# Weighted sums of a group in one burst, three banks for row maxima, and new order tables, in a one-core transformer layer

### What does this kernel compute?

```python
mod = (silu(c) @ wmod).reshape(32, 6, 1, 256)        # sa, ca, ga, sb, cb, gb
h = layernorm(x) * (1 + ca) + sa
q, k, v = split(h @ w_qkv.T + b_qkv)                 # 16 heads of 16
p = softmax(q @ k.T / 4 - (i - j), causal)
x = x + ga * ((p @ v) @ w_out.T + b_out)
h = layernorm(x) * (1 + cb) + sb
p = softmax(h @ gate_W.T)
tpi = (p > 0.3)
cnt = sum(tpi == arange(8))
x = x + gb * (((h @ expert_W) * (cnt * p)).sum(experts) @ out_W.T)
```

### Which lines change?

- `weigh` makes a whole group in one go (28 products of four heads), and the result goes to bank 6 or 7, within the order of `BANK`. The bank it had is given to the row scores, which now have three: tile n goes to bank 3 + n and waits for the read of tile k-3.
- SP no longer loads `mod_a` and `mod_c`. ACT reads scale and shift in place in `modT`.
- The weighted sums and the reciprocals are loaded in one DMA each, row r of all 16 heads first and then row r+1. Partition and half of a head's row thus change, and `w_out` and the bias of v are reordered to match: two copies on DVE in the preparation, with PE's turns of `w_out` moved behind them.
- All five tables are new.

```diff
 PE_AT = {
+    0: [(0, "out", 0, -2), (3, "ta", 0, 1)],
+    1: [(0, "out", 1, -2)],
+    2: [(0, "ta", 1, 1), (0, "mt", 1, 0), (2, "pv", 3, -1)],
+    3: [(2, "qk", 0, 1), (2, "qk", 1, 1)],
+    4: [(0, "t2", 0, -2), (1, "t2", 1, -2), (3, "v", 0, 1)],
+    5: [],
+    6: [(0, "gate", 0, -2), (3, "mt", 2, 0)],
+    7: [(0, "pv", 0, 0), (3, "qk", 2, 1), (3, "moe", 0, -2)],
+    8: [],
+    9: [(0, "mt", 3, 0), (0, "qk", 3, 1), (3, "moe", 1, -2)],
+    10: [(3, "pv", 1, 0)],
+    11: [(3, "moe", 2, -2)],
+    12: [(3, "v", 1, 1)],
+    13: [(3, "moe", 3, -2), (3, "mt", 0, 1)],
+    14: [],
+    15: [(0, "pv", 2, 0)],
 }
 BANK = {
...
+        ("pv", 0): 0, ("pv", 1): 1, ("pv", 2): 0, ("pv", 3): 1}
 ACT_AT = {
+    1: [(0, "hf_a", 0, 1), (0, "hh_a", 0, 1), (2, "negm", 1, 0), (3, "hf_a", 1, 1)],
+    2: [(0, "hh_a", 1, 1), (2, "ou", 3, -1)],
+    3: [(1, "qk_hi", 0, 1), (2, "qk_hi", 1, 1), (3, "hf_c", 0, -2), (3, "hh_c", 0, -2)],
+    4: [(0, "hf_c", 1, -2), (0, "hh_c", 1, -2)],
+    6: [(0, "vst", 0, 1), (0, "negm", 2, 0)],
+    7: [(0, "gate_exp", 0, -2), (0, "ou", 0, 0), (2, "qk_hi", 2, 1), (3, "z0", 0, -2)],
+    8: [(3, "negm", 3, 0), (3, "qk_hi", 3, 1)],
+    9: [(3, "z0", 1, -2)],
+    10: [(3, "ou", 1, 0)],
+    12: [(0, "z0", 2, -2)],
+    13: [(0, "oh", 0, -1), (0, "vst", 1, 1), (3, "negm", 0, 1), (3, "oh", 1, -1)],
+    15: [(0, "z0", 3, -2), (0, "ou", 2, 0)],
 }
 DVE_AT = {
+    0: [(3, "ot", 1, -2)],
+    1: [(2, "bn_c", 0, -2), (2, "bn_c", 1, -2), (2, "bn_c", 2, -2), (2, "bn_c", 3, -2)],
+    2: [(2, "ag_c", 0, -2)],
+    3: [(1, "qk_lo", 0, 1), (2, "qk_lo", 1, 1)],
+    4: [(1, "invert", 0, -1), (1, "rmax", 2, 0)],
+    6: [(0, "gate_max", 0, -2), (3, "gate_rest", 0, -2)],
+    7: [(0, "bn_a", 0, 2), (2, "bn_a", 1, 2), (3, "rmax", 3, 0), (3, "qk_lo", 2, 1), (3, "zs", 0, -2),
+        (3, "bn_a", 2, 2)],
+    8: [(3, "bn_a", 3, 2)],
+    10: [(0, "qk_lo", 3, 1), (3, "zs", 1, -2)],
+    12: [(0, "zs", 2, -2), (3, "rmax", 0, 1)],
+    13: [(0, "ag_a", 0, 2)],
+    14: [(0, "ol", 0, -1), (3, "ol", 1, -1)],
+    15: [(0, "zs", 3, -2), (3, "ot", 0, -1), (3, "rmax", 1, 1)],
 }
 POOL_AT = {
+    0: [(0, "hl_a", 0, 2), (0, "hl_a", 1, 2), (0, "norm_c", 0, -1), (0, "xg", 0, 0), (0, "hl_c", 0, -1),
+        (0, "hl_c", 1, -1), (0, "spread", 3, 1), (0, "om", 0, 0), (0, "om", 1, 0), (0, "finish", 0, -1)],
+    1: [(0, "norm_a", 0, 3), (0, "spread", 0, 2), (0, "finish", 1, -1), (0, "x1", 0, 0)],
+    2: [(0, "spread", 1, 2)],
+    3: [(0, "x1", 1, 0)],
+    5: [(0, "spread", 2, 2)],
 }
 SP_AT = {
+    0: [(0, "store_qk", 0, 2), (0, "store_qk", 1, 2), (0, "load_a", 0, 3), (0, "load_stack", 0, 2),
+        (0, "load_aug", 2, 1), (0, "load_stack", 1, 2), (0, "store_ou", 0, 1), (0, "store_qk", 2, 2),
+        (0, "load_aug", 3, 1), (0, "load_rz", 0, 0), (0, "store_qk", 3, 2)],
+    1: [(0, "load_stack", 2, 2), (0, "store_ou", 1, 1), (0, "load_aug", 0, 2), (0, "store_ou", 2, 1),
+        (0, "load_stack", 3, 2), (0, "load_gb", 0, 0), (0, "store_res", 0, -1), (0, "load_ga", 0, 1),
+        (0, "store_ou", 3, 1), (0, "load_aug", 1, 2)],
+    2: [(0, "load_z", 0, 1), (0, "load_o", 0, 1)],
+    3: [(0, "load_c", 0, 2), (0, "store_rz", 0, 1)],
 }
...
+        wo_p = oc[:, 0, :].rearrange("p (k d) -> p k d", k=DC)
...
-                sp.dma_start(mod_a[:], modT[:, b, 0:4]).then_inc(s["moda_loaded"], 16)
...
-            def load_o(b, c):
+            def load_o(b, _):
...
-                src = ou_d.rearrange("(c h r) t -> c h r t", c=DC, r=32)[c, :, 0:HD, :]
+                src = ou_d.rearrange("(h r) t -> r h t", r=32)[0:HD]
...
-                src = rz_d[8 * c:8 * c + 8, :].rearrange("h (o t) -> h o t", o=1).broadcast_to([8, HD, S])
+                src = rz_d.rearrange("(o h) t -> o h t", o=1).broadcast_to([HD, H, S])
...
+            pe.wait_ge(s["set_dve"], WO_P)
+            for c in range(DC):
+                for k in range(DC):
+                    x_ = turn(12 + c * 2 + k, wo_p[:, k, c * P:(c + 1) * P])
...
-                bank = ps[:, MX + (3 * pos + n) % 2, :]
+                bank = ps[:, MX + n, :]
...
-                    wait(pe, "mx_read", bm * 48 + 3 * pos + n - 1)
+                    wait(pe, "mx_read", bm * 48 + 3 * pos + n - 2)
...
+            def weigh(b, g):
+
+                dst = to("pv", g, b)
+                wait(pe, "exp_done", b * 48 + 12 * (g + 1))
+                wait(pe, "va_ready", b * 4 + g + 1)
+                for kt in range(QT):
+                    w = (QT - 1 - kt) * P
                     for j in range(4):
                         h = 4 * g + j
+                        x_ = mm(dst[32 * j:32 * j + 32, kt * P:(kt + 1) * P], va[:, kt, h, :],
+                                prob[:, h % 8, kt * P:(kt + 1) * P], start=(kt == 0), stop=(kt == QT - 1))
+                    if w:
+                        for j in range(4):
+                            h = 4 * g + j
+                            mm(dst[32 * j:32 * j + 32, (kt + 1) * P:S], va[:, kt, h, :],
+                               prob[:, h % 8, PCOL[kt]:PCOL[kt] + w], start=False, stop=False)
                 x_.then_inc(s["pv_done"], 1)
...
+            for u in range(DC):
+                step(v.tensor_copy(wo_p[:, u, :].rearrange("p (c r a) -> p c r a", c=DC, r=HD),
+                                   wo_nat[:, u, :].rearrange("p (a c r) -> p c r a", c=DC, r=HD)))
```

More of the change, by code:

```diff
@@ L281, in build @@
         READ = {"ta": ("hha_ready", 2), "qk": ("qk_lo", 4), "mt": ("nm_ready", 4), "t2": ("hhc_ready", 2),
-                "gate": ("gate_step", 8), "moe": ("zs_ready", 4), "v": ("v_evicted", 2), "out": ("ot_ready", 2)}
+                "gate": ("gate_step", 8), "moe": ("zs_ready", 4), "v": ("v_evicted", 2), "out": ("ot_ready", 2),
+                "pv": ("ou_ready", 4)}
         def live(b):
@@ L301, in play @@
                     part(i, t, place)
[L303 to L310, removed]
+        SIDE = [(t, name, n, off) for t in range(SLOTS) for at, name, n, off in sorted(PE_AT.get(t, []), key=lambda x: x[0])]
         def before(name, n, b):
@@ L415, in store_ou @@
                 wait(sp, "ou_ready", b * 4 + g + 1)
-                for c in range(DC):
-                    wait(sp, f"oc_loaded{c}", b * 16)
+                wait(sp, "oc_loaded", b * 16)
                 wait(sp, "zc_loaded", b * 16)
@@ L669, in both @@
                         row_score(bm, pos, hm, n, m)
-            def weigh(b, g, kt):
-                if kt == 0:
-                    wait(pe, "exp_done", b * 48 + 12 * (g + 1))
-                    wait(pe, "va_ready", b * 4 + g + 1)
-                    wait(pe, "ou_ready", b * 4 + g)
-                for j in range(4):
-                    h = 4 * g + j
-                    x_ = mm(ps[32 * j:32 * j + 32, PVB, kt * P:(kt + 1) * P], va[:, kt, h, :],
-                            prob[:, h % 8, kt * P:(kt + 1) * P], start=(kt == 0), stop=(kt == LAST[g] == QT - 1))
-                if kt < QT - 1:
+            def weigh(b, g):
[4 more added lines that the diff above has]
+                    w = (QT - 1 - kt) * P
                     for j in range(4):
                         h = 4 * g + j
-                        w = (QT - 1 - kt) * P
-                        x_ = mm(ps[32 * j:32 * j + 32, PVB, (kt + 1) * P:S], va[:, kt, h, :],
-                                prob[:, h % 8, PCOL[kt]:PCOL[kt] + w], start=False, stop=(kt == LAST[g]))
+                        x_ = mm(dst[32 * j:32 * j + 32, kt * P:(kt + 1) * P], va[:, kt, h, :],
[5 more added lines that the diff above has]
+                               prob[:, h % 8, PCOL[kt]:PCOL[kt] + w], start=False, stop=False)
                 x_.then_inc(s["pv_done"], 1)
-            steps = dict(ta=ta, t2=t2, qk=qk, v=v_, mt=mt, out=out_, gate=gate, moe=moe)
+            steps = dict(ta=ta, t2=t2, qk=qk, v=v_, mt=mt, out=out_, gate=gate, moe=moe, pv=weigh)
             def one(i):
@@ L764, in sums_out @@
             def sums_out(b, g):
-                wait(act, "pv_done", b * 16 + 4 * g + 4)
+                wait(act, "pv_done", b * 4 + g + 1)
                 if g == 0:
                     wait(act, "ou_stored", b * 64)
-                nc.scalar.activation(ou[:, g, :], ps[:, PVB, :], ACT.Copy).then_inc(s["ou_ready"], 1)
+                nc.scalar.activation(ou[:, g, :], ps[:, MISC + BANK["pv", g], :], ACT.Copy).then_inc(s["ou_ready"], 1)
             def gate_exp(b, _):
@@ L790, in one @@
                     play(i, t, ACT_AT, steps, lambda i, t, n: live(i) and exp(i, t, n))
-            hf_a_, hh_a_ = turned("ta", "ta_ready", mod_a, "moda_loaded", hf_a, hh_a, "hfa_ready", "hha_ready", "hla_ready",
+            hf_a_, hh_a_ = turned("ta", "ta_ready", 0, hf_a, hh_a, "hfa_ready", "hha_ready", "hla_ready",
                                   [("v_ready", 2), ("qk_ready", 4)])
-            hf_c_, hh_c_ = turned("t2", "t2_ready", mod_c, "modc_loaded", hf_c, hh_c, "hfc_ready", "hhc_ready", "hlc_ready",
```

(1 more changed line is left out.)

102 lines of the change are left out of this document (27 added, 75 removed), and 18 rows, old and new, of tables (ACT_AT, DVE_AT, PE_AT).

### What does the profiler show before the change?

The page is one execution under the profiler, slowest core; times in us unless marked ns, Lnnn a source line. Parts: engine busy times, 40 slices in busy tenths (PEclk is TensorE's granted clock), DMA queues, the critical chain, the costliest instruction groups (busy, mean ns, idle before and its releaser), DMA issues.

```text
span 1729.1 us, 56545 instructions
## 1 busy us (share of the span) xinstructions
PE 1572.8 (91%) x21456; PEld 908.7 (53%) x21456; DVE 1339.0 (77%) x3072; ACT 1179.7 (68%) x2466; POOL 804.2 (47%) x871
## 2 busy tenths in 40 slices
PE   5789999999999999999999999999999999999984
PEld 4355555555555555555555555555555554555542
DVE  4677888888878887888788888888887887788733
ACT  1277777777767777777777776777777767777652
POOL 1113444555544455554445555444555544455345
PEclk8699999999999999999999999999999999999986
DMA  3234445544444544444554444445544345544421
GB/s 119 86 114 141 150 159 171 156 130 145 130 137 159 158 153 141 139 129 150 159 162 150 140 145 122 151 159 163 152 137 144 119 155 159 156 131 140 129 90 51
DMA packets 212052, 241.23 MB, mean 140 GB/s; under 512 B 33246, under 2 KB 158118, under 8 KB 211782
## 3 DMA queue, kind: packets, MB, share of 16 engines
q1 hardware_dynamic: 211788, 237.62, 43.9%
HBM read 135.06 MB, written 101.81 MB: 137 GB/s over the span
## 4 chain that ended last, share of the span: by engine, by line
PE 49%; DMA 16%; SPq 13%; ACT 9%; DVE 6%; issue 6%; POOL 2%; POOLq 0%; ACTq 0%; DVEq 0%
PE ps L534 19%; PE ps L633 9%; ACT prob L714 6%; DMA zc<-ou_d 5%; PE ps L628 5%; PE ps L679 5%; PE ps L685 5%; DMA qs<-negm 4%; DMA ou_d<-ou 3%; SPq L404 3%; SPq L411 3%; SPq L403 3%; DVE mxp L906 3%; PE ps L648 2%; ACT hh_a L730 2%
## 5 line engine op out<-in xcount | busy, mean ns | idle before, releaser
L906 DVE TENSOR_REDUCE mxp<-ps 128x4 f32<-128x512 f32 (+1 forms) x1536 | 869.9, 597 | 266.7 <-PE ps L648 257.6
L714 ACT ACTIVATE prob<-ps 128x512 f32<-128x512 f32 (+1 forms) x1536 | 760.1, 527 | 257.5 <-PE ps L633 251.1
L633 PE MATMUL ps<-qs,kz 50*128 50x128 f16 (+2 forms) x3584 | 467.5, 241 | 27.0 <-DVE mxp L906 22.9
L648 PE MATMUL ps<-kz,qs 49*128 49x128 f16 (+1 forms) x4096 | 475.0, 233 | 2.3 <-DVE mxp L906 2.3
L633 PEld LDWEIGHTS ps<-qs,kz 50*128 50x128 f16 x3584 | 261.7, 94 | 243.7 <-ACT prob L714 139.5
L648 PEld LDWEIGHTS ps<-kz,qs 49*128 49x128 f16 x4096 | 275.3, 95 | 9.6 <-DVE mxp L906 4.9
L628 PE MATMUL ps<-mk 64*128 64x256 bf16 x1024 | 199.1, 274 | 72.3 <-DMA qs<-negm 42.4
L685 PE MATMUL ps<-prob,va 128*32 128x384 f32 (+2 forms) x3072 | 238.6, 383 | 0.0
L644 PE MATMUL ps<-mk 64*128 64x256 bf16 x1024 | 201.7, 277 | 6.0 <-DMA kz<-qk_d 4.5
L679 PE MATMUL ps<-prob,va 128*32 128x128 f32 x4096 | 204.9, 284 | 0.0
L1041 POOL TENSOR_TENSOR om<-oc,rz 128x512 f32<-128x512 f32 x64 | 81.4, 1271 | 212.6 <-DMA rz<-rz_d 204.2
(11 more groups left out here) (116 smaller groups left out, 2915.2 us busy)
## 6 DMA issues: line engine op xcount, KB each, us to landing
qk_d<-qk_st SPq DMA_DIRECT2D x128, 256.0 KB, 2.4
ou_d<-ou SPq DMA_DIRECT2D x128, 256.0 KB, 2.2
qs<-qk_d SPq DMA_DIRECT2D x256, 96.0 KB, 2.9
kz<-qk_d SPq DMA_DIRECT2D x256, 96.0 KB, 3.0
xa<-in_L_attn_x SPq DMA_DIRECT2D x32, 512.0 KB, 3.8
qk_d<-qk_st SPq DMA_DIRECT2D x128, 128.0 KB, 3.1
xc<-in_L_attn_x SPq DMA_DIRECT2D x32, 512.0 KB, 4.0
oc<-ou_d SPq DMA_DIRECT2D x64, 256.0 KB
```

What stands on the lines that cost most here:

```text
L633: x_ = mm(bank[:, col:col + w * P], kz[rows, h // 2, kt * P:(kt + 1) * P], qs[rows, h // 2, qt * P:(qt + w) * P], start=(n > 0), stop=(n > ...
L648: x_ = mm(bank[:, col * P:(col + w) * P], qs[rows, h // 2, qt * P:(qt + 1) * P], kz[rows, h // 2, kt * P:(kt + w) * P], start=(n > 0), sto ...
L714: nc.scalar.activation(prob[:, h % 8, at:at + w], ps[:, ST + n, 0:w], ACT.Exp, scale=1.0 / FS).then_inc(s["exp_done"], 1)
L906: v.tensor_reduce(mxp[:, g % 2, at, first:first + apart * (BLOCKS[n] - 1) + 1:apart], bank.rearrange("p (m k) -> p m k", k=P), AX.X, ALU.m ...
```

### What were the times without the change?

| what | value |
|---|---|
| median of 2 runs | 1738.78 us (1735.08 to 1742.48) |
| the profiled execution: its time | 1731.08 us |
| its span, first to last instruction | 1729.1 us |
| mean granted TensorE clock | 0.967 |
| PE busy | 1572.8 us, 91% of the span |
| DVE busy | 1339.0 us, 77% |
| ACT busy | 1179.7 us, 68% |
| POOL busy | 804.2 us, 47% |
| chain that ended last | PE 49%, DMA 16%, SP's queue 13%, ACT 9%, DVE 6% |

### Faster or slower?

New time over old: 0.9355, so faster.

| what | before | after |
|---|---|---|
| median of the runs | 1732.85 us (10 runs, 1727.17 to 1742.48) | 1622.24 us (11 runs, 1615.11 to 1627.9) |
| profiled span | 1729.1 us | 1615.8 us |
| mean granted clock | 0.967 | 0.973 |

The ratio is 0.9355, 95% interval 0.9332 to 0.9378. Forecast were 1651 us, range 1600 to 1718: the direction and the range hold, and the gain came out larger, 111 us where 84 were worked out.

What follows compares the result with a forecast made beforehand. PE's serial order was taken to bind: columns 39.9, changes of kind 3.7 and waits 4.3 make 47.9 us per iteration against 50.6; over 31 iterations 84 us off 1731.1, 1647, plus 4: 1651 us, range 1600 to 1718.

Steps and rivals of the forecast that it cites:

- Fewer insertions: On PE, 18 insertion points of side work instead of 29 mean fewer changes of kind, saving 2.3 us per iteration.
- Columns the same: PE's work in matmul columns and transposes stays at 39.9 us per iteration.
- I give this no term of its own: Three banks for row scores: no gain of their own counted; they keep the waits below small.
- rival of a lighter round: Three banks let DVE and ACT run ahead, (a) and (b) halve: waits 3.0, iteration 46.6, 1611 us; chance 0.20.
- The burst costs nothing: Weighted sums of a whole group on PE, 2.27 + 0.2 us feeding nobody: no cost taken, 3.1 to 3.2 per iteration if uncovered.
- The wait of slot 4 goes: PE's wait at slot 4's first score for the maxima's loads, 1.3 us per iteration, disappears.
- (a): Slots 3 to 5: waits around qk 0 and qk 1, which come together, 1.5 us per iteration.
- (b): Slots 8 and 9: mt 3 and qk 3 wait for qk 2's low part and zs 0, 1.1 us per iteration.
- (c): Slot 8's first score waits for SP's chain of stores and loads ending in maxima 2: 0.3 us, bounds 0 and 3.9.
- SP's chain decides: Rival: stores and loads in slots 2 to 8 land late, 3.9 us more per iteration at slot 8, 1772 us; chance 0.08.
- o and rz by row: Merged loads of o and rz: rz lands 4.3 us after issue, bound 8.6; 2 us of slack before slot 13.
- Once: Outside the loop: +2 us for reordering w_out before PE's last turns, -2 for the drain at the end; they cancel.

Runs made afterwards that it cites:

- (3): The changed kernel with each burst of weighted sums cut in two, four insertion points more: 1657.84 us, ratio 0.9547.
- (5): The changed kernel with an extra product of 8 columns between score tiles 0 and 1 in 15 of 16 slots: 1675.95 us, ratio 0.9677.
- (2): The changed kernel with two banks for row scores instead of three, tables unchanged: 2051.94 us, ratio 1.1812.
- (1): The kernel before, without the loads of the modulation on SP, scale and shift read in place: 1682.9 us, ratio 0.9693.
- (6): The changed kernel with the two modulation loads put back, mod_a behind the load of x, mod_c behind that of rz: 1615.98 us, ratio 0.9336.
- (7): The changed kernel with o and rz loaded by head, two issues each, and w_out in its own order: 1631.43 us, ratio 0.9424.
- experiment 4: The changed kernel with load_c and store_rz moved on SP behind the stores of q and k 0 and 1 and the load of x: 1575.17 us.

### Why was the prediction right, and where it was off?

**PE's serial order binds: right.** Experiments 3 and 5 lengthen it without giving other engines work, and the time follows, less what a wait absorbs.

**Fewer insertions, 2.3 us: right.** 60 changes per iteration became 37, as counted, at 0.097: 2.2 us, 69 over 31 iterations. The 0.10 is lost time and no wait (5).

**Columns the same: off by 0.5 us.** The weighted sums of an iteration went from 9.1 to 8.8, since a group now ends once and not four times, and the scores lost 0.15.

**"I give this no term of its own" (three banks): the step that was mis-sized most.** PE's waits for the reads of row maxima were 50.4 us before and 11.3 after, over all of PE's lines: 39 us, 1.3 per iteration, which my sum left in the 4.7 of waits and gave back in the 4.3. The row stood in the view of waits beside the 42.4 that I did read. My rival of a lighter round had the sign of it, but was argued from DVE's waiting for PE, not from PE's for DVE. What the banks alone would do under the old tables wasn't tried; under the new ones they decide (2).

**The burst costs nothing: right as far as the runs go.** Cut bursts made the kernel slower, though with a new wait in them (3), and DVE's and ACT's waits fell against the kernel before.

**The wait of slot 4 goes: right**, with all of its 1.3 us (1). The cause given, SP's standing for ScalarE, fits as well: the same loads at a place where SP stands anyway cost nothing (6). The 42.4 us that I divided by the iterations held 12.0 us of slot 8, where a wait stood already.

**The waits left.** By PE's gaps, (a) came to 0.8 instead of 1.5, (b) to 0.4 instead of 1.1, so both were counted at twice or more; (c) to 1.2 instead of 0.3. The sign that the prediction set for a wrong (c), first scores of slot 8 that wait for loads, thus came true. The chain of (c) had the right place and the right order from the reciprocal on, but its head and its lengths were partly others. SP's stand for POOL's `xg` was left out. The reciprocal ended at 14.5 and not at 15.4: `zc` landed in 2.1 us (median) instead of 3.3, and then the reciprocal had to wait its turn on DVE. Behind it the chain lost this lead and more: maxima 2 were issued at 23.0 in the mean against 22.2 forecast (23.8 in the iteration shown). Its issues were counted at 0.45, and in the iteration shown one store took 1.95 and one load of `kz` 1.34; the last store landed 3.6 us after its issue, in the mean, instead of 3.1. PE came there at 24.5 against my 24.7. The rival "SP's chain decides" had this place, but its price was too high: it took 4.9 for that store and 4.8 for `zc`. Taken together, the waits fell by 1.2 us per iteration with the small steps, where I had 0.4. The iteration of 46.5 us and the time of 1622 lie nearer to the rival of a lighter round (46.6, 1611) than to my own sum (47.9, 1651), and (a) and (b) did halve, as it said; that the banks are the reason for this is not shown.

**o and rz by row: right, off the path.** The whole load of rz lands in 4.3 to 6.0 us, median 4.8:

```profile
L418 SPq DMA_DIRECT2D rz<-rz_d x32: 519/573/584, 144.4 to 1570.8; - x32
...
DMA to landing us min/median/max: 4.3/4.8/6.0
```

One half took 4.34 in the earlier trace rows; the bound of 8.6 is not seen. What I didn't name is that loads in halves make the stores of q and k land later, which is worth 9 us (7). The Trainium skill (DMA: Bandwidth & Descriptors, Why a DMA increments its semaphore by 16 and not by 1) lets a copy run on the largest number of engines, up to 16, that divides the slowest dimension of both sides. By that rule the whole load would take what a half took. The trace agrees within 0.5 us (4.8 and 4.34).

**Once.** The +2 and -2 that should cancel were +0.2 and +1.3: little, but the drain's sign was wrong.

By PE's gaps, iterations 4 to 27 are 3.9 us shorter (2.2 changes, 0.5 columns, 1.2 waits) where I had 2.7; over all 31, the first ones with less in them, it is 3.6 to 3.7.

### What carries over to other kernels?

Read the waits of the binding engine in both directions: how long others wait for it says that it binds, how long it waits for each of them says where a buffer more can help. In a strict queue ask of each entry what it waits for and who stands behind it: a load and a small store that wait for late results of two engines, moved together behind urgent stores, were worth 47 us, while a load in a place where the queue stands anyway was free. And price an insertion by its changes of tile shape, but take off what the next wait absorbs.

### What did the runs show of the hardware?

- A change between half-array and full-array products costs PE 0.095 to 0.107 us even around a product of 8 columns (5).
- SP's issue of a store of q and k has a median of 0.37 us but goes up to 1.95, a load of `kz` 0.43 and up to 2.06; the two on the chain shown above take 2.5 us more than their medians:

```profile
L381 SPq DMA_DIRECT2D kz<-qk_d x256: 309/431/2062, 50.3 to 1513.7; - x128
L364 SPq DMA_DIRECT2D qk_d<-qk_st x128: 319/372/1952, 46.4 to 1498.4; - x128
```

- In experiment 4 transfers issued closer together landed later. The loads of x for two batches follow each other within 1 us, and the median landing of one rose from 4.6 us to 7.4, that of the 128 KB stores ahead of them from 3.1 to 4.8. It cost nothing, since the chain had come earlier by more:

```profile
qk_d<-qk_st SPq DMA_DIRECT2D x128, 128.0 KB, 4.8
xc<-in_L_attn_x SPq DMA_DIRECT2D x32, 512.0 KB, 7.4
```
